# First normalised rows: ScalarE normalises, Pool halves, transposing DMAs of SP turn them; second ones halved by Pool ahead of its bookkeeping

## The chip, the cores and the metric
One core of a Trainium2 chip runs the kernel. The metric is device microseconds of that core, lower is better. Engines: PE (TensorE, matmuls), ACT (ScalarE), DVE (VectorE), POOL (GpSimd), SP (here it only issues DMAs). They run their own instruction streams in order and meet only at semaphores.

## The reference, cut to what matters
64 graphs of 128 nodes with 128 features each.

```python
x = x + gnn(layernorm(x), adj)      # gnn: two attention layers, 4 heads, masked by adj > 0
x = x + ffn(layernorm(x))           # ffn: 8 experts; per token the two best by the gate
# gnn: h0 = mha(n); h1 = mha([n, h0]); relu([n, h0, h1] @ Wout + bout)
# mha: softmax(where(adj > 0, q k^T / sqrt(d), -1e9)) v
# ffn: sum over the two chosen experts of gelu(t @ W1[e] + b1[e]) @ W2[e] + b2[e]
```

A choice of experts depends on small differences, so every product is made from halves: a value is split in an fp16 part ("hi") and the rest ("lo"), and a product is three matmuls (hi·hi, hi·lo, lo·hi).

## The kernel before, in words
A first stage makes the graph network and sends each token's row to a slot of its pair of experts in HBM; a second stage of 91 tiles of 128 slots makes the experts. The change touches the first stage only.

**Units and steps.** A unit is two graphs (256 tokens); there are 32. In step i each engine runs through its own written list of (work, lag) pairs (`ORDER` for PE, `ACT_ORDER`, `DVE_ORDER`, `POOL_ORDER`, `SP_ORDER`), and does the work named for unit i - lag; `steps` makes the streams from the lists. Works in `PAIRED` are done once for two units, so they fall in every second step. I call a step even when it holds `root2`, `norm2`, `ranks` and `book`, and odd when it holds `gate` and `slots`. Nothing else sets the order: an engine stands still at the first wait that isn't met.

**First normalised rows** (`rows_x`, lag 0, on POOL lag -1). The DVE has made mean and rstd of each row. Pool multiplies the unit's rows by rstd (L561), makes the mask from adj (L564), adds the shift (L567): xn, f32. PE turns xn with two transposing matmuls into PSUM bank V (L1061), ACT copies the bank to fp16 (L725, hi of xT), DVE subtracts (L873, lo). `qkv0` (L1076 to L1080 and L347) and, a step later, `qkv1` and then `output` read xT.

**Second normalised rows and the gate** (per pair of units). DVE's `residual` adds the network's output to x and aggregates its variance (mv, L939). Pool's `root2` makes root and shift from it (L588 to L597). ACT's `norm2` applies them (L768, xn2; the trace calls the tile xn too) and, later in its list, `high2` copies it to fp16 (L775). Pool's `low2` subtracts (L605); in Pool's list it stands behind `book`, some 25 small instructions that give the classes of tokens their slots, which wait for PE's `ranks` copied out by ACT (rk, L782). SP then issues four transposing DMAs, x2T<-pay (L432). In the next step PE's `gate` waits for them; the DVE's `choose` (L953 to L973: two best experts, their code, the membership matrix) waits for gate, and the DVE stands in order, with the maxima for the softmax (`scores0`, L898) and h0T (L879) behind `choose`. `ranks` of the same pair is a step later, `slots` on DVE and `scatter` on POOL (L656, four indirect DMAs) two.

**SP's queue.** SP issues all loads of x, adj and most weights first, then per step adj for a later unit (L397) and the turned second rows. ACT issues eight fills of the slots (blank, about 12 MB) in steps 2 to 5.

Of the kernel before, what the change touches and what calls it, by code (L numbers as in the profile page):

```python
# [11 lines left out]
F16 = mybir.dt.float16  # L12
# [20 lines left out]
ORDER = (("rows_x", 0), ("output", 3), ("sums0", 1), ("qkv0", 0), ("probs1", 2),  # L33
         ("rows_h0", 1), ("scores0", 0), ("gate", 4), ("ranks", 5), ("sums1", 2), ("qkv1", 1), ("rows_h1", 2),
         ("probs0", 0), ("scores1", 1))
PAIRED = ("gate", "ranks", "root2", "norm2", "high2", "low2", "slots", "book", "scatter")
# [3 lines left out]
ACT_ORDER = (("rows_x", 0), ("scores1", 2), ("qkv0", 0), ("probs1", 2), ("rows_h0", 1), ("norm2", 3), ("scores0", 0),  # L40
             ("ranks", 5), ("qkv1", 1), ("rows_h1", 2), ("high2", 3), ("probs0", 0))
DVE_ORDER = (("qkv1", 2), ("rows_h1", 3), ("probs0", 1), ("scores1", 2), ("rows_x", 0), ("output", 3),
             ("sums0", 1), ("qkv0", 0), ("probs1", 2), ("slots", 6), ("gate", 4), ("scores0", 0), ("rows_h0", 1), ("sums1", 2))
# [3 lines left out]
BANK = {"rows_x": "V", "rows_h0": "Q", "rows_h1": "X", "q0": "Q", "k0": "X", "q1": "O", "k1": "Q", "v0": "V",  # L47
# [3 lines left out]
HIGH = ("rows_x", "rows_h0", "rows_h1", "q0", "k0", "v0", "q1", "k1", "v1")  # L51
# [18 lines left out]
def gnn_moe_kernel(nc, x, adj, Wq0, bq0, Wk0, bk0, Wv0, bv0, Wq1, bq1, Wk1, bk1, Wv1, bv1,  # L70
# [33 lines left out]
    with ExitStack() as ctx:  # L104
# [6 lines left out]
        def sem(name):  # L111
            return ctx.enter_context(nc.semaphore(name))
# [93 lines left out]
        xn = ring(2, "xn", [P, U, D])  # L206
        xT = ring(4, "xT", [P, 2, TOK], F16)
# [39 lines left out]
        mask_set, xn_mul, xn_set = sem("mask_set"), sem("xn_mul"), sem("xn_set")  # L247
# [140 lines left out]
        with nc.Block() as block:  # L388

            @block.sync  # L390
            def _(sp):
# [42 lines left out]

                next_adjacency(2, 2)
                steps(SP_ORDER, {"rows_x": next_adjacency, "low2": turn_normalised})

# [19 lines left out]
            def _(pool):  # L457
# [94 lines left out]
                def rows_x(u, r):  # L552
# [30 lines left out]
                def root_again(u, r):  # L583
# [9 lines left out]
                    if j >= 1:  # L593
                        pool.wait_ge(hi2_set, j)
# [6 lines left out]
                def low_normalised(u, r):  # L601
# [46 lines left out]
                def scatter(u, r):  # L648
# [4 lines left out]
                    for b in range(G):  # L653
                        if j >= 1:
# [4 lines left out]
                rows_x(0, 0)  # L659
                steps(POOL_ORDER, {"rows_x": lambda u, r: u and rows_x(u, r), "root2": root_again,  # L660
                                   "low2": low_normalised, "book": book, "scatter": scatter},
# [14 lines left out]
            def _(act):  # L676
# [42 lines left out]

                def rows_hi(dst, bias, work, u):  # L720
# [580 lines left out]
```

## Time and profile before

| what | value |
|---|---|
| median of 3 runs | 841.42 us (840.2 to 843.09) |
| profiled execution | 841.12 us, its span 839.4 us |
| busy in the span | PE 565.1 (67%), DVE 544.4 (65%), ACT 463.0 (55%), POOL 429.2 (51%) |
| step cadence, middle of stage 1 | 13.45 us (even) and 24.18 us (odd) |
| second stage, from the table load on | 653.7 to the end, 185.7 us |
| DMA | 55.21 MB, 0.8 of the engines' time in the first 80 us, 0.0 to 0.1 up to 650 us |

No engine is busy for more than two thirds of the span, and the even steps are just over half as long as the odd ones. Such a profile is read by asking what each engine waits for in the long steps, not by the busiest engine.

### The profile page before, as it was taken

What the parts mean: (1) busy time and instruction counts of PE and PEld (TensorE: products, weight loads), DVE (VectorE), ACT (ScalarE), POOL (GpSimd) and SP (SyncE); (2) the same over time, 40 slices, a digit from 0 to 9 for tenths busy, and PEclk for the clock granted to TensorE, in tenths of its full rate; (3) what the DMA queues carried; (4) which work ended last, traced back from release to release, by engine and by line L of the source; (5) the groups of instructions that cost most, each with busy time, mean ns of one, the idle gap of its engine ahead of it and who ended that gap; (6) DMA issues with size and microseconds to landing.
All of it is one profiled execution on the core that took longest, in us unless ns stands there. A gap on an engine that the chain in (4) does not pass through costs nothing. (4 is left out here: it accounts for less than half of the span.)

```text
span 839.4 us, 22739 instructions
## 1 busy us (share of the span) xinstructions
PE 565.1 (67%) x8303; PEld 467.7 (56%) x8303; DVE 544.4 (65%) x1571; ACT 463.0 (55%) x1413; POOL 429.2 (51%) x867
## 2 busy tenths in 40 slices
PE   2898668595776859586675859586310588888883
PEld 1676556474564637465464647364210577777782
DVE  5798677685675767585675767575411377777772
ACT  4678557483655747374654738374310466666661
POOL 4325474844637263553727264452555256656663
PEclk9799788796978879696978879696755799999997
DMA  8888010101011010101101010101101344455430
GB/s 228 254 264 277 18 32 24 54 2 53 18 38 47 7 54 2 52 6 49 27 28 49 6 53 2 40 8 34 41 1 52 90 105 108 112 113 110 96 78 1
DMA packets 95438, 55.21 MB, mean 66 GB/s; under 512 B 49226, under 2 KB 91629, under 8 KB 95330
## 3 DMA queue, kind: packets, MB, share of 16 engines
q1 hardware_dynamic: 77138, 27.76, 14.8%
q0 software_dynamic: 5984, 13.13, 5.1%
q10 hardware_dynamic: 12208, 12.87, 4.6%
q8 instruction: 69, 1.13, 0.6%
q14 instruction: 39, 0.32, 0.1%
HBM read 17.78 MB, written 27.55 MB: 54 GB/s over the span
## 5 line engine op out<-in xcount | busy, mean ns | idle before, releaser
L749 ACT ACTIVATE pr<-bS,nmax 128x128 f32<-128x128 f32 x512 | 138.5, 379 | 167.9 <-DVE nmax L898 167.9
L669 POOL DMA_INDIRECT out<-ysum,rows x91 | 100.0, 1098 | 77.5 <-DVE ysum L1033 55.1
L588 POOL TENSOR_SCALAR ve<-mv 128x4 f32<-128x4 f32 x16 | 3.7, 233 | 178.5 <-DVE mv L939 178.5
L898 DVE TENSOR_REDUCE nmax<-bS 128x4 f32<-128x512 f32 x128 | 82.2, 683 | 11.5 <-PE bS L1109 11.3
L347 PE MATMUL bX<-wg_hi,x2T 128*128 128x8 f16 x128 | 7.7, 170 | 112.6 <-DMA x2T<-pay 109.4
L1138 PE MATMUL bT<-ident,pr 128*128 128x128 f32 x512 | 80.2, 307 | 4.3 <-ACT pr L749 4.2
L656 POOL DMA_INDIRECT slots<-pay,slot x64 | 64.4, 1007 | 19.7 <-issue 16.9
L1138 PEld LDWEIGHTS bT<-ident,pr 128*128 128x128 f32 x512 | 67.9, 161 | 6.2 <-ACT pr L749 6.0
L1020 DVE CAST staged<-staged 128x512 f16<-128x512 f32 x91 | 43.2, 475 | 43.1 <-ACT staged L815 39.2
L347 PEld LDWEIGHTS bX<-wg_hi,x2T 128*128 128x128 f16 x128 | 6.3, 104 | 115.4 <-DMA x2T<-pay 112.0
L953 DVE TENSOR_TENSOR gs<-bX,bg_bc 128x32 f32<-128x32 f32 x16 | 3.1, 192 | 97.2 <-PE bX L347 97.2
L1022 DVE TENSOR_TENSOR staged<-staged 128x512 f16<-128x512 f32 x91 | 63.0, 692 | 3.1
L865 DVE TENSOR_TENSOR pr0T_lo<-bT,pr0T_hi 128x512 f16<-128x512 f32 x64 | 42.4, 688 | 14.9 <-ACT pr0T_hi L717 14.8
L815 ACT ACTIVATE staged<-bQ,bcols 128x128 f32<-128x128 f32 x124 | 35.4, 368 | 20.0 <-PE bQ L347 18.3
L347 PE MATMUL bQ<-staged,experts 128*128 128x128 f16 x372 | 26.4, 222 | 29.3 <-issue 20.3
L815 ACT ACTIVATE staged<-bV,bcols 128x128 f32<-128x128 f32 x120 | 34.2, 367 | 20.8 <-PE bV L347 20.6
L815 ACT ACTIVATE staged<-bO,bcols 128x128 f32<-128x128 f32 x120 | 34.2, 368 | 19.3 <-PE bO L347 19.2
L347 PE MATMUL bV<-wa_hi,xT 128*128 128x128 f16 x256 | 43.8, 245 | 0.0
L865 DVE TENSOR_TENSOR pr1T_lo<-bT,pr1T_hi 128x512 f16<-128x512 f32 x64 | 41.4, 686 | 1.8 <-ACT pr1T_hi L717 1.7
L886 DVE SCALAR_TENSOR_TENSOR q1T<-bO,bcols,q1T 128x256 f16<-128x256 f32 x32 | 15.4, 482 | 41.7 <-ACT q1T L737 41.7
L1080 PE MATMUL bO<-h0T,wa_hi 128*128 128x256 f16 x32 | 10.6, 332 | 47.3 <-DVE h0T L879 47.3
L717 ACT ACTIVATE pr0T_hi<-bT 128x512 f16<-128x512 f32 x64 | 37.4, 637 | 9.0 <-PE bT L1138 9.0
(245 smaller groups left out, 2201.4 us busy)
## 6 DMA issues: line engine op xcount, KB each, us to landing
slots<-blank ACTq DMA_DIRECT2D x5, 1496.0 KB, 6.4
rows<-slots SPq DMA_DIRECT2D x22, 264.0 KB
slots<-blank ACTq DMA_DIRECT2D x3, 1632.0 KB, 10.9
adj<-in_adj SPq DMA_DIRECT2D x32, 128.0 KB, 2.1
xs<-in_x SPq DMA_DIRECT2D x7, 512.0 KB, 7.5
staged<-slots SPq DMA_TRANSPOSE x91
out<-ysum,rows POOLq DMA_INDIRECT x91, 2.4
staged<-in_L_ffn_W SPq DMA_DIRECT2D x1, 1024.0 KB
```

The lines of the kernel that those rows point to most:

```text
L347: last = nc.tensor.matmul(dst, a, b, start=(m == 0), stop=(m == len(terms) - 1))
L656: nc.gpsimd.indirect_dma_start(slots[:, :], bass.IndirectOffsetOnAxis(slot[j % 2][:, b:b + 1], 0), pay[j % PAYS][:, b, :], None).then_inc( ...
L669: nc.gpsimd.indirect_dma_start(flat, bass.IndirectOffsetOnAxis(rows[i // SET % SETS][:, i % SET, D:D + 1].bitcast(U32), 0), ysum[k][:, :], ...
L717: nc.scalar.activation(prT_hi[l][r][:, j, :, :].rearrange("p a b -> p (a b)"), bT[j][:, :], ACT.Copy).then_inc(T_hi[j], 1)
L749: last = nc.scalar.activation(pr[l][r][:, j, a, :], bS[j][:, a * T:(a + 1) * T], ACT.Exp, bias=nmax[l][r][:, j, a:a + 1])
L815: last = nc.scalar.activation(hg[i % 2][:, q, :], bH[i % 3][:, q * SLOTS:(q + 1) * SLOTS], ACT.Gelu, bias=bcols_b[:, bass.ds(at + 4 * (6 + ...
L865: nc.vector.tensor_tensor(prT_lo[l][r][:, j, :, :].rearrange("p a b -> p (a b)"), bT[j][:, :], prT_hi[l][r][:, j, :, :].rearrange("p a b - ...
L886: nc.vector.scalar_tensor_tensor(out=dst[l][r][:, 1, :], in0=bank_of(f)[:, 0:TOK], scalar=bias[l], in1=dst[l][r][:, 0, :], op0=ALU.add, op ...
L898: nc.vector.tensor_reduce(nmax[l][r][:, j, :], bS[j][:, :].rearrange("p (a k) -> p a k", k=T), axis=AX.X, op=ALU.max, negate=True).then_in ...
L1020: nc.vector.tensor_copy(hg_hi[i % HIDDEN][:, :, :], hg[i % 2][:, :, :]).then_inc(H_hi, 1)
L1022: nc.vector.tensor_tensor(hg_lo[i % HIDDEN][:, :, :].rearrange("p c t -> p (c t)"), hg[i % 2][:, :, :].rearrange("p c t -> p (c t)"), hg_h ...
L1138: last = nc.tensor.transpose(bT[j][:, a * T:(a + 1) * T], pr[l][r][:, j, a, :], ident[:, :])
```

## The change: what it does
- `rows_x` is gone from PE, and with it the use of bank V by it, ACT's copy and DVE's subtraction. ACT's new `xn` (lag -1) normalises each graph's rows in one activation with scale rstd and bias nmr. Pool's `rows_x` becomes `mask` (as before) and `halves_x`: a cast of xn to fp16 and a subtraction, both into xp. SP's new `turn_x` issues two transposing DMAs per unit, xT<-xp.
- `high2` is gone from ACT; Pool's `halves2` casts and subtracts, and stands right behind `root2`, ahead of `book`.
- The DVE's `choose` ends behind the indices; the rest (`class`: code and membership) stands at the end of the step.
- The DVE's row statistics for the second part come before its steps instead of inside step 0; ACT's layer-1 weights come right behind its first normalisation.

```diff
-POOL_ORDER = (("rows_x", -1), ("root2", 3), ("book", 5), ("low2", 3), ("scatter", 6))
-SP_ORDER = (("rows_x", -3), ("low2", 3))
+POOL_ORDER = (("mask", -1), ("halves_x", -1), ("root2", 3), ("halves2", 3), ("book", 5), ("scatter", 6))
+SP_ORDER = (("adj", -3), ("turn_x", -1), ("halves2", 3))
...
+                def turn_x(u, r):
+                    sp.wait_ge(xlo_set, u + 1)
+                    if u >= 4:
+                        sp.wait_ge(fill[BANK["output"]], n("output", u - 4) + 1)
+                    for g in range(U):
+                        sp.dma_start_transpose(xT[r][:, :, g * T:(g + 1) * T],
+                                               xp[r][:, g, :, :].rearrange("p a d -> p (a d)")).then_inc(xT_in[u % 2], 16)
                 next_adjacency(2, 2)
+                turn_x(0, 0)
...
+                def halves_x(u, r):
+                    pool.wait_ge(xn_set, u + 1)
+                    if u >= 2:
+                        pool.wait_ge(xT_in[u % 2], 16 * U * (u // 2))
+                    nc.gpsimd.tensor_copy(xp[r][:, :, 0, :], xn[r][:, :, :]).then_inc(xhi_set, 1)
+                    pool.wait_ge(xhi_set, u + 1)
+                    nc.gpsimd.tensor_tensor(xp[r][:, :, 1, :], xn[r][:, :, :], xp[r][:, :, 0, :],
+                                            ALU.subtract).then_inc(xlo_set, 1)
...
+                def halve_normalised(u, r):
                     j = u // 2
                     k = j % PAYS
+                    pool.wait_ge(xn2_set, j + 1)
+                    nc.gpsimd.tensor_copy(pay_part(k, 0), xn2[:, :, :]).then_inc(hi2_set, 1)
...
+                def normalise_x(u, r):
+                    act.wait_ge(ln_ready, 1 + sum((u + 1) * U > end for end in LN_ENDS))
+                    if u >= 2:
+                        act.wait_ge(xlo_set, u - 1)
+                    for g in range(U):
+                        b = u * U + g
+                        last = nc.scalar.activation(xn[r][:, g, :], xs[:, b, :], ACT.Identity, bias=nmr[:, b:b + 1],
+                                                    scale=rstd[:, b:b + 1])
+                    last.then_inc(xn_set, 1)
+                    if u == 0:
+                        layer_1_weights()
+                        layer_norm_root(act, 1)
...
+                def classify(u, r):
+                    j = u // 2
+                    dve.wait_ge(top_step, TOP_STEPS * j + 2)
+                    then_top(j, 3, nc.vector.tensor_copy(topf[:, :, :], topi[:, :, 0:2]))
...
+                    if l == 0:
+                        pe.wait_ge(xT_in[u % 2], 16 * U * (u // 2 + 1))
```

What stands in SP's stream at the start, before: the last loads (W2 into staged), then adj for six units, then the first turned second rows.

```order
L418 DMA staged<-in_L_ffn_W 128x8x256
L419 DMA staged<-in_L_ffn_W 128x16x128
L397 DMA adj<-in_adj 128x2x128 x6
L432 DMA_TRANSPOSE x2T<-pay 128x2x128 x4
L397 DMA adj<-in_adj 128x2x128 x2
```

And after, in the same place, with the turned rows of units 0, 1, 2 and so on between the adj loads:

```order
L421 DMA staged<-in_L_ffn_W 128x8x256
L422 DMA staged<-in_L_ffn_W 128x16x128
L400 DMA adj<-in_adj 128x2x128
L443 DMA_TRANSPOSE xT<-xp 128x2x128 x2
L400 DMA adj<-in_adj 128x2x128
L443 DMA_TRANSPOSE xT<-xp 128x2x128 x2
```

The first rows that PE needs are now turned by a DMA that SP issues behind all its loads.

Pool in an even step of the middle, before: from the end of `book` over `low2` (pay<-xn,pay) to the next unit's rows and the scatter.

```order
L645 TENSOR_TENSOR room<-grow,need 128x28
L646 TENSOR_TENSOR end_at<-end_at,lift 128x28
L605 TENSOR_TENSOR pay<-xn,pay 128x4x128
L561 TENSOR_TENSOR xn<-xs,rstd 128x256
L564 TENSOR_SCALAR mask<-adj 128x256
L567 TENSOR_TENSOR xn<-xn,nmr 128x256
L656 DMA slots<-pay,slot 11648x272 x4
```

After: the cast and the subtraction of pay follow the end of `root2` (shift, IOTA), and `book` begins behind them.

```order
L605 TENSOR_SCALAR shift<-shift 128x4
L606 IOTA pay 128x4
L613 CAST pay<-xn 128x4x128
L615 TENSOR_TENSOR pay<-xn,pay 128x4x128
L628 CAST pay<-ab 128x4x2
L632 COPY scan<-scan 128x1
```

Both halves of the second rows have moved from behind some 25 instructions to ahead of them.

The DVE in an odd step, before: behind the indices (topi) the code and membership, then the maxima of `scores0`.

```order
L963 MAX_INDEX topi<-top,gs 128x8 x4
L965 CAST topf<-topi 128x8
L967 TENSOR_TENSOR ab<-topf 128x4
L968 TENSOR_TENSOR ab<-topf 128x4
L969 SCALAR_TENSOR_TENSOR code<-ab 128x4
L973 TENSOR_TENSOR member<-pair_codes,code 128x112
L898 TENSOR_REDUCE nmax_1<-bS 128x4 x2
L879 SCALAR_TENSOR_TENSOR h0T<-bQ,bcols,h0T 128x256
```

After, in the same place:

```order
L968 MAX_INDEX topi<-top,gs 128x8 x4
L904 TENSOR_REDUCE nmax_1<-bS 128x4 x2
L884 SCALAR_TENSOR_TENSOR h0T<-bQ,bcols,h0T 128x256
L920 RECIPROCAL rden_1<-bV 128x8
L922 TENSOR_TENSOR hn_1<-bV,rden_1 128x256
L974 CAST topf<-topi 128x8
L976 TENSOR_TENSOR ab<-topf 128x4
L977 TENSOR_TENSOR ab<-topf 128x4
L978 SCALAR_TENSOR_TENSOR code<-ab 128x4
L982 TENSOR_TENSOR member<-pair_codes,code 128x112
```

Five instructions have moved from ahead of the maxima to behind h0T and the normalisation of layer 1's sums.

## Rows read from the trace of the kernel before
**Rows 1.** A stretch of the span: length, busy (instructions) per engine, clock, DMA share, GB/s.

```profile
75.50:582.50 507.00, 357.05 (x5013) 280.83 (x5011) 341.81 (x1024) 292.56 (x865) 263.48 (x587) 0.81 0.13 34
```

**Rows 2.** The same view of one even and one odd step.

```profile
394.86:408.31 13.45, 12.05 (x191) 9.83 (x192) 10.62 (x26) 11.78 (x36) 5.75 (x21) 1.00 0.01 2
408.31:432.49 24.18, 14.31 (x185) 10.93 (x183) 14.32 (x50) 9.74 (x29) 13.16 (x24) 0.72 0.17 46
```

**Rows 3.** Waits of the whole span: waiting and waited for, us in total, times, longest.

```profile
DVE gs L953 <- PE bX L347: 97.2, 16, 8.4
```

**Rows 4.** Timeline of PE: the end of an odd step's scores0, then its gate.

```profile
413.69 0.51 PE L1109 MATMUL bS<-k0T,q0T 32*128 32x128 f16 x12 [0.18 <-PE bS L1109]
420.61 0.19 PE L347 MATMUL bX<-wg_hi,x2T 128*128 128x8 f16 x1 [6.41 <-DMA x2T<-pay]
```

**Rows 5.** Timeline of POOL in the even step: root2, book, low2.

```profile
397.71 0.23 POOL L588 TENSOR_SCALAR ve<-mv 128x4 f32<-128x4 f32 x1 [11.96 <-DVE mv L939]
...
404.77 0.18 POOL L622 COPY scan<-scan 128x1 f32<-128x1 f32 x1 [3.71 <-ACT rk L782]
...
412.26 1.15 POOL L605 TENSOR_TENSOR pay<-xn,pay 128x512 f16<-128x512 f32 x1
```

**Rows 6.** Timeline of ACT in that step: norm2, exponentials, high2.

```profile
400.84 1.65 ACT L768 ACTIVATE xn<-pay,shift,root 128x128 f32<-128x128 f32 x4 [0.74 <-POOL shift L597]
402.39 2.13 ACT L749 ACTIVATE pr<-bS,nmax 128x128 f32<-128x128 f32 x8
...
405.89 0.70 ACT L775 ACTIVATE pay<-xn 128x512 f16<-128x512 f32 x1
```

**Rows 7.** Timeline of SP: the first four transposing DMAs, and four of the middle.

```profile
74.81 9.16 SPq L432 DMA_TRANSPOSE x2T<-pay  x4
...
413.44 6.01 SPq L432 DMA_TRANSPOSE x2T<-pay  x4
```

**Rows 8.** Timeline of DVE: maxima of the even step; choose and maxima of the odd.

```profile
400.78 1.29 DVE L898 TENSOR_REDUCE nmax<-bS 128x4 f32<-128x512 f32 x2 [0.21 <-PE bS L1109]
...
421.13 0.19 DVE L953 TENSOR_TENSOR gs<-bX,bg_bc 128x32 f32<-128x32 f32 x1 [6.43 <-PE bX L347]
...
422.69 0.17 DVE L965 CAST topf<-topi 128x8 f32<-128x8 uint32 x1
...
423.97 1.28 DVE L898 TENSOR_REDUCE nmax<-bS 128x4 f32<-128x512 f32 x2
```

**Rows 9.** Costs on POOL: mask and a cast (timeline), the scatter (page).

```profile
11.00 1.07 POOL L564 TENSOR_SCALAR mask<-adj 128x256 bf16<-128x256 int32 x1
...
37.31 0.29 POOL L503 CAST bout_part<-bout_bc 128x128 bf16<-128x128 f32 x1
...
L656 POOL DMA_INDIRECT slots<-pay,slot x64 | 64.4, 1007 | 19.7 <-issue 16.9
```

**Rows 10.** By tile, Pool's subtraction: duration ns min/median/max, first and last start.

```profile
L605 POOL TENSOR_TENSOR pay<-xn,pay x16: 1152/1155/1157, 73.6 to 627.1; 128x512 f16<-128x512 f32 x16
```

**Rows 11.** Timelines at the start: PE, ACT, SP, POOL.

```profile
11.04 0.37 PE L1076 MATMUL bQ<-xT,wa_hi 128*128 128x256 f16 x1 [0.63 <-ACT xT L725]
...
15.94 0.45 ACT L737 ACTIVATE q0T<-bQ,bcols 128x256 f16<-128x256 f32 x1
...
22.47 12.50 SPq L397 DMA_DIRECT2D adj<-in_adj  x3
...
32.82 0.61 POOL L561 TENSOR_TENSOR xn<-xs,rstd 128x256 f32<-128x256 f32 x1 [17.57 <-DMA adj<-in_adj]
```

**Rows 12.** Timelines at the end of stage 1: POOL and DVE.

```profile
614.63 0.23 POOL L588 TENSOR_SCALAR ve<-mv 128x4 f32<-128x4 f32 x1 [10.59 <-DVE mv L939]
...
627.11 1.15 POOL L605 TENSOR_TENSOR pay<-xn,pay 128x512 f16<-128x512 f32 x1
...
635.60 0.19 DVE L953 TENSOR_TENSOR gs<-bX,bg_bc 128x32 f32<-128x32 f32 x1 [8.45 <-PE bX L347]
...
637.75 0.29 POOL L618 CAST pay<-ab 128x8 int32<-128x8 f32 x1 [4.38 <-DVE code L969]
```

More of the change, by code:

```diff
@@ L27 @@
 MASKED = -(2.0 ** 100)
-ORDER = (("rows_x", 0), ("output", 3), ("sums0", 1), ("qkv0", 0), ("probs1", 2),
+ORDER = (("output", 3), ("sums0", 1), ("qkv0", 0), ("probs1", 2),
          ("rows_h0", 1), ("scores0", 0), ("gate", 4), ("ranks", 5), ("sums1", 2), ("qkv1", 1), ("rows_h1", 2),
          ("probs0", 0), ("scores1", 1))
-PAIRED = ("gate", "ranks", "root2", "norm2", "high2", "low2", "slots", "book", "scatter")
+PAIRED = ("gate", "class", "ranks", "root2", "norm2", "halves2", "slots", "book", "scatter")
 LAST = 6
[L40 to L43, printed above, removed]
-POOL_ORDER = (("rows_x", -1), ("root2", 3), ("book", 5), ("low2", 3), ("scatter", 6))
-SP_ORDER = (("rows_x", -3), ("low2", 3))
-BANK = {"rows_x": "V", "rows_h0": "Q", "rows_h1": "X", "q0": "Q", "k0": "X", "q1": "O", "k1": "Q", "v0": "V",
+ACT_ORDER = (("xn", -1), ("scores1", 2), ("qkv0", 0), ("probs1", 2), ("rows_h0", 1), ("norm2", 3), ("scores0", 0),
+             ("ranks", 5), ("qkv1", 1), ("rows_h1", 2), ("probs0", 0))
+DVE_ORDER = (("qkv1", 2), ("rows_h1", 3), ("probs0", 1), ("scores1", 2), ("output", 3),
+             ("sums0", 1), ("qkv0", 0), ("probs1", 2), ("slots", 6), ("gate", 4), ("scores0", 0), ("rows_h0", 1), ("sums1", 2),
+             ("class", 4))
+POOL_ORDER = (("mask", -1), ("halves_x", -1), ("root2", 3), ("halves2", 3), ("book", 5), ("scatter", 6))
+SP_ORDER = (("adj", -3), ("turn_x", -1), ("halves2", 3))
+BANK = {"rows_h0": "Q", "rows_h1": "X", "q0": "Q", "k0": "X", "q1": "O", "k1": "Q", "v0": "V",
         "v1": "V", "output": "X", "sums0": "O", "sums1": "V", "scores0": "S", "scores1": "S", "probs0": "T",
         "probs1": "T", "gate": "X", "ranks": "X"}
-HIGH = ("rows_x", "rows_h0", "rows_h1", "q0", "k0", "v0", "q1", "k1", "v1")
+HIGH = ("rows_h0", "rows_h1", "q0", "k0", "v0", "q1", "k1", "v1")
 def due(work, u, units):
@@ L433, in turn_normalised @@
                                                pay[j % PAYS][:, b, 0:D].bitcast(F16)).then_inc(x2T_in[j % 2], 16)
+                def turn_x(u, r):
[5 more added lines that the diff above has]
+                                               xp[r][:, g, :, :].rearrange("p a d -> p (a d)")).then_inc(xT_in[u % 2], 16)
                 next_adjacency(2, 2)
-                steps(SP_ORDER, {"rows_x": next_adjacency, "low2": turn_normalised})
+                turn_x(0, 0)
+                steps(SP_ORDER, {"adj": next_adjacency, "turn_x": lambda u, r: u and turn_x(u, r), "halves2": turn_normalised})
                 for b in range(G):
@@ L657, in scatter @@
                                                      pay[j % PAYS][:, b, :], None).then_inc(scattered[b], 16)
-                rows_x(0, 0)
-                steps(POOL_ORDER, {"rows_x": lambda u, r: u and rows_x(u, r), "root2": root_again,
-                                   "low2": low_normalised, "book": book, "scatter": scatter},
+                mask(0, 0)
+                halves_x(0, 0)
+                steps(POOL_ORDER, {"mask": lambda u, r: u and mask(u, r), "halves_x": lambda u, r: u and halves_x(u, r), "root2": root_again,
+                                   "halves2": halve_normalised, "book": book, "scatter": scatter},
                       {1: layer_1_weights, 2: lambda: (constants(), split_bout()), 4: low_gate, 5: split_b2,
```

73 lines of the change are left out of this document (22 added, 51 removed).

## The prediction
> **What bounds the kernel now.** I read the page first: no engine is busy for more than 67% of the span, so waits decide. Then the stretches: from the first `output` of PE at 75.5 us to the one at 582.5 us lie 507.0 us with a mean granted clock of 0.81 [rows 1]. These are 27 steps; the 14 gates of pairs 0 to 13 fall in them. One even and one odd step, cut at the DVE's maxima of `scores1` (call that moment T), show two different machines [rows 2]: the even step takes 13.45 us, PE is busy for 12.05 of them at clock 1.00, ACT for 11.78. The odd one takes 24.18 us, PE is busy for 14.31 and the clock is at 0.72 on average, that is, part of it at 1.2 GHz, after PE has stood still. A pair is 37.63 us, and 13.5 pairs are 508, which is the stretch.
>
> What the odd step waits for is in the list of waits and in PE's timeline: `scores0` ends at 414.2, the gate begins at 420.61, released by the DMAs of x2T [rows 4]; the DVE, which has `choose` ahead of the maxima, waits with it, 97.2 us in 16 times [rows 3]. The maxima follow at 423.97 only, 15.66 us after T, where the even step has them 400.78 - 394.86 = 5.92 after T [rows 8]. So the loop that ends last is: mv, `root2`, `norm2`, (Pool in `book`), `low2`, four transposing DMAs, gate, `choose`, maxima. Its times from mv (Pool's first instruction, 397.71): ACT's `norm2` begins at +3.13 and is done at +4.78 [rows 6]; then nothing is missing but the two halves, yet Pool is given to `book`, waits for rk until 404.77, and gets to the subtraction at 412.26, +14.55 [rows 5]. It is done at 413.41; SP issues the four DMAs from 413.44 to 419.45 [rows 7], and the gate begins 7.2 us behind the subtraction.
>
> **The second rows: the gain.** `halves2` stands ahead of `book`. Its cast of 512 columns isn't in the trace; the nearest row is a cast of 128 columns at 0.29 [rows 9]. Linear scaling gives 1.16, a fixed part less; no less than 0.29. I take 0.6, as the subtraction of 512 columns, which reads two inputs, takes 1.155 [rows 10]. Then both halves are done at +4.78 + 0.1 + 0.6 + 0.1 + 1.16 = +6.75, and the four DMAs, by the same 7.2, have landed at about +14. The gate's place on PE is at +16.5 (414.2 - 397.71), so it no longer waits, with some 2.3 us to spare, less what `turn_x` takes: its two DMAs of that step are issued when PE's `output` is filled, before mv, and at 1.5 us each (6.01 / 4) are out of SP's way by +3.
>
> What is late next in the odd step? The gate, begun at 414.2, gives `choose` its bank 0.52 us later (421.13 - 420.61), at T + 6.4, and by then the DVE's `slots` is over too; `choose` down to the indices takes 422.69 - 421.13 = 1.55 us (before, 2.84 up to the maxima). So the maxima begin at T + 7.95 instead of T + 15.66. The second half of the step, maxima to next T, was 8.52 in the odd step (432.49 - 423.97) at the low clock, 7.53 in the even. Without the idle stretch I expect the high clock; the odd step has neither `norm2` ahead of its exponentials (402.39 - 400.78 = 1.61 us from maxima to exponentials, where 0.7 is enough) nor `high2`. The DVE's `class`, 1.3 us, fills time in which the DVE waits for ACT's q1. Bounds 6.1 (ACT alone) and 8.5 (clock stays low); I take 6.8. Odd step: 7.95 + 6.8 = 14.7.
>
> The even step loses `high2` ahead of ACT's copies of the turned probabilities (0.52, from 405.89 to the next start at 406.41) and little else; PE is 90% busy in it. 12.8 instead of 13.45, bounds 12.4 and 13.45.
>
> Pair 27.5 against 37.63. Over the stretch: 14 x 14.7 + 13 x 12.8 = 372.2 against 507.0, **-134.8**.
>
> **The first rows: moved, at nearly nothing in the middle.** PE loses two transposes per unit, ACT a copy of 0.4 and the DVE a subtraction of 0.4; ACT gains two activations of 0.41 (1.65 / 4, [rows 6]), which stand ahead of the exponentials, where ACT waits for maxima anyway. Pool loses a multiplication and an addition of 0.61 each and gains a cast (0.3 to 0.6) and a subtraction of about 0.6: even. The path of xT becomes long: xn, halves, two DMAs of 1.5 us and 1.2 to land, some 4.3 us. In the middle it is covered, since it is begun a step ahead. The worst case is the unit whose halves stand behind `book`: Pool ends `book` at about +14.5, then mask (1.07 and a gap, [rows 9]) and halves 1.2 give +16.9, landed at +21.2; PE needs it near +26.5 (mv of the next even step at +27.5). 5 us to spare.
>
> The Trainium skill speaks against this move: VectorE: DVE Perf Modes, "The three transpose paths", has 390 ns for a 128x128 transpose on TensorE and 1309 ns on the DMA crossbar, and its rules tell to use TensorE where PSUM will do. The trace agrees on the order of size. By that rule a unit would lose some 2 us; with the cover above, nothing.
>
> Pool's whole round per pair: 6.75 to the second halves, `book` 7.4 (404.77 to 412.2), two masks and halves 4.7, scatter (64.4 + 19.7) / 16 = 5.3 [rows 9], in sum 24.2 and with waits perhaps 25.4. It fits in 27.5, but barely. In steps 5 to 9 Pool also splits b2 and expert weights, 4.6 us per pair more for two pairs: 30 against 27.5, **+5**.
>
> **The first rows at the start: the loss.** Before, PE begins unit 0 at 11.04. Now SP issues its DMAs behind all loads. adj of unit 2 is issued at 22.47 and its landing lets Pool go at 32.82 [rows 11]: a latency of 10.3 us behind the loads. The first xT stands right behind that adj in the same queue; landed at 33.3 at best, 34.5 with its own 1.2; 38 if the queue blocks as for adj (three took 12.5 us). I take 34.5, a shift of 23.5. One part comes back: in step 0 ACT made q0T only at 15.94, behind its weights and the root, where PE needs about a microsecond from 11.04 on to fill the bank; that work is now done while everybody waits, -3.9. Net **+19.5**, bounds +8 (the DMA goes its own way past the loads) and +25. The early steps themselves, (75.5 - 11.04) / 5 = 12.9 us each, don't shrink: they are light, and the length of their chain sets them.
>
> **The end of stage 1.** For pair 15 mv is at 614.63 and the subtraction done at 628.26 [rows 12], now at 614.63 + 6.75 = 621.4, so gate and class come 6.9 earlier; pair 14's gate by the same count some 6.5, since PE reaches its place a little later. But Pool's `book` of pair 14 now comes behind the halves and ends at 621.4 + 7.4 = 628.8, its scatter at 634.1, and only then `book` 15 begins, which before had its first instruction at 637.75 and waited a little more for ranks: 4.8 of the 6.9 are left. **-11.3** together. The second stage is untouched.
>
> **Sum.** 841.1 - 134.8 + 5 + 19.5 - 11.3 = 719.5, from the profiled execution's 841.12, which is within 0.3 us of the median of 841.42. I predict **719**.
>
> **Rivals.**
> 1. *The step is longer: Pool or the clock bounds it.* For it: Pool's 25.4 of 27.5, and one late `root2` holds ACT's in-order `norm2` and with it the exponentials; PE still stands for about 2.5 us at h0T in odd steps, and in the odd step before the clock was low after a stop of 6.4 us. Pair at 29.5 to 31: 13.5 x 2 to 3.5 = +27 to +47, 746 to 766. Against: only small waits remain. The Trainium skill, GPSIMD Engine Reference, "Key points", says Pool shares SBUF interfaces with VectorE and contends with two-input DVE instructions; the subtraction's 1152 to 1157 ns in 16 runs show none of it.
> 2. *The gate still waits.* 8 transposing DMAs per pair instead of 4; the first four, under the fills, took 9.16 us instead of 6.01 [rows 7]. If they land twice as late everywhere (14.4), x2T is there at +21.2, 4.7 behind the gate's place, and the clock falls with it: odd step near 21, 14 x 6.5 = +91, 810. Against: in the middle the DMA engines are busy for 0.01 to 0.17 [rows 2].
> 3. *Shorter.* DVE and ACT have 24.9 and 21.5 us of work in a pair [rows 2]; if the second halves of both steps come to the even step's bound, the pair is 26 and the time 699, and less if the start is cheap (688).
> 4. *Slower than before.* The place is PE's wait for xT ahead of `qkv0`, in every step, since SP in order has the second rows' DMAs and Pool's `book` ahead of them. Price: from +26.5 of landing on, each us late is a us per pair. To eat 122 us the pair must be 36.6, landing at +35.6 instead of +21.2, or a path of 18.7 us instead of 4.3. Beyond that it is slower; at 24 us, 841 + 13.5 x 5.3 = 912. The traces show 9.2 at worst.
> 5. *It doesn't do what it says*, the gate's wait being set by something else that comes last then (rk, ranks). The order shows no such wait ahead of the gate.
>
> **How the numbers follow.** Forecast (pair 26.8 to 28.8, 705 to 735) 0.50; shorter 0.17; rival 1, 0.20; rival 2, 0.08; slower 0.03; within 0.3% of before 0.02 (0.3%, 2.5 us, is about what a measurement of this kernel can tell). Faster by more than 0.3%: 0.95, same 0.02, slower 0.03. The range, until a tenth is left out at either side: 694 to 756; it takes in the start's bounds and the odd step's 6.1 to 8.5 (14 x 1.7 = 24 up).
>
> **What would show it.** Right: no wait of `gs` on the gate beyond 1 us in the middle; odd steps near 14.7 and even near 12.8 between maxima of `scores1`; the clock near 1.0 from 100 us on; PE's first `qkv0` near 34.5 with a wait for the DMA of xT; Pool with under 3 us idle per pair. Wrong: a standing wait of PE for xT or x2T, ACT waiting for Pool's shift by more than 1 us, a pair above 29, a start before 25 or after 40.

## The result, and the profile after

The changed kernel takes **737.1 us** (median of 4 runs, 736.15 to 737.35) against 840.8 us for the kernel before on the same chip: a ratio of 0.876, with a 95% interval of 0.874 to 0.879. It is faster by 104 us; the forecast was 719, the range 694 to 756. Below, "the span" is that of the profiled execution, 735.5 us (before, 839.4).

Five stretches of the changed kernel, columns as in [rows 1]. They are: up to the second bank of `qkv0` of unit 0, up to the first `output` of the 27 steps, those 27 steps, the rest of the first stage, and the second stage:

```profile
0.00:34.09 34.09, 0.89 (x5) 0.62 (x6) 6.19 (x39) 6.36 (x15) 9.16 (x18) 1.00 0.91 239
34.09:99.34 65.25, 51.25 (x672) 37.28 (x671) 54.39 (x145) 48.78 (x138) 24.44 (x75) 0.98 0.67 200
99.34:490.79 391.45, 331.83 (x4961) 266.75 (x4959) 323.68 (x997) 293.76 (x874) 261.18 (x594) 0.91 0.18 49
490.79:550.01 59.22, 16.64 (x243) 13.20 (x240) 19.36 (x85) 12.62 (x37) 40.18 (x106) 0.63 0.13 38
550.01:735.50 185.49, 137.60 (x2366) 133.73 (x2366) 123.13 (x274) 105.07 (x365) 100.16 (x91) 0.95 0.41 90
```

The third line answers [rows 1]: 391.45 us instead of 507.0, at a mean clock of 0.91 instead of 0.81. The ledger against the kernel before is:

| part | before | after | difference | forecast |
|---|---|---|---|---|
| up to the first `output` of the 27 steps | 75.5 | 99.3 | +23.8 | +19.5 |
| the 27 steps | 507.0 | 391.45 | -115.6 | -129.8 |
| the rest of the first stage | 71.2 | 59.2 | -12.0 | -11.3 |
| second stage | 185.7 | 185.5 | -0.2 | 0 |

In the middle Pool now halves the second rows ahead of `book`; the timeline of POOL in the changed kernel, to be laid beside [rows 5]:

```profile
322.89 0.23 POOL L598 TENSOR_SCALAR ve<-mv 128x4 f32<-128x4 f32 x1 [1.88 <-DVE mv L945]
...
327.74 0.61 POOL L613 CAST pay<-xn 128x512 f16<-128x512 f32 x1 [1.65 <-ACT xn L786]
328.43 1.16 POOL L615 TENSOR_TENSOR pay<-xn,pay 128x512 f16<-128x512 f32 x1
...
329.96 0.18 POOL L632 COPY scan<-scan 128x1 f32<-128x1 f32 x1 [0.23 <-ACT rk L795]
```

The cast took 0.61 us (I had taken 0.6), and both halves are done at 329.59, 6.70 us behind mv; 6.75 was forecast, 15.70 it was before. The wait for rk, 3.71 us in [rows 5], is 0.23 here: the work ahead of `book` fills it. The waits of the changed kernel over the whole span:

```profile
ACT pr L767 <- DVE nmax L904: 88.4, 48, 5.4
PE bO L1093 <- DVE h0T L884: 38.0, 31, 3.1
PE bQ L1089 <- DMA xT<-xp: 26.7, 1, 26.7
PE bX L350 <- DMA x2T<-pay: 15.2, 2, 13.3
```

The columns are those of [rows 3]. The last two lines tell that both sets of transposing DMAs are hidden but for the start and the end: PE waits for xT once, at the start, and for x2T in two gates only (one under the fills, one at the end, 13.3 us), where it had waited in 15 of its 16 gates. The DVE's wait of 97.2 us for the gate [rows 3] is gone. What stays with PE is the second line, its wait for `h0T`.

Where the remaining time of an odd step goes is seen in stretches cut at the DVE's maxima, in the changed kernel, columns as above: the first half of one odd step, its second half, the second half of two other odd steps, and an even step.

```profile
333.00:340.88 7.88, 6.95 (x132) 5.63 (x130) 7.32 (x33) 4.51 (x14) 6.84 (x19) 1.00 0.15 36
340.88:348.53 7.65, 5.75 (x56) 4.72 (x57) 6.06 (x17) 5.67 (x16) 4.39 (x6) 0.78 0.35 109
369.08:376.42 7.34, 5.44 (x56) 4.32 (x57) 6.06 (x18) 5.51 (x16) 4.40 (x6) 0.77 0.37 114
311.60:320.33 8.73, 6.84 (x56) 5.32 (x57) 6.20 (x17) 5.83 (x16) 4.72 (x6) 0.61 0.30 94
320.33:333.00 12.67, 11.42 (x183) 9.10 (x184) 10.26 (x26) 11.48 (x35) 7.83 (x22) 1.00 0.12 24
```

The first half lasts 7.88 us, as forecast (7.95). The second was forecast at 6.8 and takes 7.3 to 8.7. It is longest where the clock is lowest: with 56 matmuls each time, 7.34 us at 0.77 and 8.73 us at 0.61. (The one at 0.78 takes 7.65, so the clock isn't all of it.) The beginning of such a second half, timeline of PE in the changed kernel:

```profile
342.60 0.28 PE L1093 MATMUL bO<-h0T,wa_hi 128*128 128x256 f16 x1 [2.15 <-DVE h0T L884]
342.72 0.27 PE L1089 MATMUL bQ<-xT,wa_hi 128*128 128x256 f16 x1
342.83 0.36 PE L1090 MATMUL bQ<-xT,wa_lo 128*128 128x256 f16 x1
342.98 0.42 PE L1093 MATMUL bQ<-xT,wa_hi 128*128 128x256 f16 x1
343.20 0.42 PE L1089 MATMUL bQ<-h0T,wa_hi 128*128 128x256 f16 x1
```

PE stood for 2.15 us until the DVE's `h0T`; it resumes at 0.27 us a matmul and 0.4 us later is at 0.42, the lower level (1.2 GHz). And what the DVE did in those 2.15 us, timeline of DVE in the changed kernel:

```profile
339.22 0.17 DVE L998 CAST slot<-slot_f 128x4 uint32<-128x4 f32 x1
339.31 0.19 DVE L958 TENSOR_TENSOR gs<-bX,bg_bc 128x32 f32<-128x32 f32 x1
...
340.81 0.16 DVE L968 FIND_INDEX8 topi<-top,gs 128x8 uint32<-128x8 f32 x1
340.88 1.27 DVE L904 TENSOR_REDUCE nmax<-bS 128x4 f32<-128x512 f32 x2
342.07 0.48 DVE L884 SCALAR_TENSOR_TENSOR h0T<-bQ,bcols,h0T 128x256 f16<-128x256 f32 x1
```

`gs` no longer waits for the gate, but `choose` still stands ahead of the maxima and of `h0T`, and its 1.57 us (339.31 to 340.88) are the larger part of PE's stop. That is the theory for the 14 us too many in the middle: **the odd step is long because of this stop and of the clock that falls behind it**. The rivals are that Pool's tightness or the extra transposing DMAs lengthen it. For the +4.3 us too much at the start another reason is needed.

### The profile page after: what moved, and what is told of

It reads as the page before. It is cut to its first block and busy times, and to the rows that moved or that the text cites. A ratio compares the mean times of both kernels' runs of the same rounds, so it can differ in the third digit from the quotient of the medians.

```text
span 735.5 us, 22671 instructions
## 1 busy us (share of the span) xinstructions
PE 538.2 (73%) x8239; PEld 451.6 (61%) x8239; DVE 526.8 (72%) x1539; ACT 466.6 (63%) x1429; POOL 435.1 (59%) x883
## 5 line engine op out<-in xcount | busy, mean ns | idle before, releaser
L1151 PE MATMUL bT<-ident,pr 128*128 128x128 f32 x512 | 76.3, 295 | 5.8 <-ACT pr L767 5.7
L1151 PEld LDWEIGHTS bT<-ident,pr 128*128 128x128 f32 x512 | 63.7, 154 | 9.0 <-ACT pr L767 8.4
L576 POOL CAST xp<-xn 128x256 f16<-128x256 f32 x32 | 13.7, 429 | 79.7 <-ACT xn L737 78.8
L569 POOL TENSOR_SCALAR mask<-adj 128x256 bf16<-128x256 int32 x32 | 34.6, 1081 | 21.2 <-DMA adj<-in_adj 18.8
L350 PEld LDWEIGHTS bQ<-staged,experts 128*128 x372 | 22.4, 99 | 33.0 <-issue 33.0
L1122 PEld LDWEIGHTS bS<-k1T,q1T 32*128 32x128 f16 x768 | 22.9, 93 | 31.9 <-issue 15.8
L1122 PE MATMUL bS<-k1T,q1T 32*128 32x128 f16 x768 | 33.6, 218 | 11.5 <-DVE k1T L892 5.7
L892 DVE SCALAR_TENSOR_TENSOR q0T<-bQ,bcols,q0T 128x256 f16<-128x256 f32 x32 | 15.5, 484 | 35.8 <-ACT q0T L755 35.8
L1111 PE MATMUL bS<-mask,ident_b 128*128 128x512 bf16 x128 | 41.0, 404 | 0.0
```

The source lines that it names most:

```text
L350: last = nc.tensor.matmul(dst, a, b, start=(m == 0), stop=(m == len(terms) - 1))
L1111: nc.tensor.matmul(bS[j][:, :], ident_b[:, :], mask_b[r][:, :, :].rearrange("p u k -> p (u k)").unsqueeze(1) .broadcast_to([P, 2, TOK]), s ...
L1122: last = nc.tensor.matmul(bS[j][:, a * T:(a + 1) * T], qT[l][r][hs, qh, ts], kT[l][r][hs, kh, ts], start=False, stop=(qh, kh) == (1, 0) an ...
L1151: last = nc.tensor.transpose(bT[j][:, a * T:(a + 1) * T], pr[l][r][:, j, a, :], ident[:, :])
```

## Experiments

The kernel before ran beside them at 841.08, 840.83 and 841.66 us in three groups.

### Only the second rows

`second_only` is the kernel before with the second part of the change alone: Pool takes over ACT's `high2`, ahead of `book`. `choose` stays whole. The edit's main lines:

```diff
-PAIRED = ("gate", "ranks", "root2", "norm2", "high2", "low2", ...)
+PAIRED = ("gate", "ranks", "root2", "norm2", "low2", ...)
-POOL_ORDER = (("rows_x", -1), ("root2", 3), ("book", 5), ("low2", 3), ("scatter", 6))
+POOL_ORDER = (("rows_x", -1), ("root2", 3), ("low2", 3), ("book", 5), ("scatter", 6))
```

> The kernel before with one part of the change: the second rows' two halves on Pool ahead of its bookkeeping; the first rows stay on PE, ACT and DVE, and the DVE's choose stays whole. Theory (nearly the whole gain is the gate's wait; the first rows' move costs 19 to 24 us at the start and is even in the middle): no wait at the gate, odd steps 1.3 us longer than the changed kernel's for the choose in one piece, all steps 0.3 longer for the DVE's subtraction, start 19 us earlier: 737 + 14 x 1.6 + 13 x 0.3 - 19 = about 744. Rival (taking two transposes and a bank off PE shortens the steps by itself): a pair stays 2 us or more longer than that, 770 to 790.

Measured: 742.6 us, ratio 0.883 (0.881 to 0.885). Its middle pair, even step and odd step between two `output`s:

```profile
310.71:323.56 12.85, 11.45 (x185) 9.25 (x182) 10.43 (x27) 11.05 (x34) 7.18 (x21) 1.00 0.06 12
323.56:341.42 17.86, 14.17 (x191) 11.32 (x189) 14.16 (x50) 9.96 (x29) 12.37 (x24) 0.81 0.19 56
```

So this part alone gives 98.5 of the 104 us. The rest of the change (first rows, and `class` split off) takes about 23 us from the 27 steps (414.4 here, 391.45 there) and loses 20.8 at the start (first `output` of the 27 steps at 78.5 here, 99.3 there): little is left of it, 5.5 us between the two medians.

### Both halves behind the bookkeeping

```diff
-POOL_ORDER = (("mask", -1), ("halves_x", -1), ("root2", 3), ("halves2", 3), ("book", 5), ("scatter", 6))
+POOL_ORDER = (("mask", -1), ("halves_x", -1), ("root2", 3), ("book", 5), ("halves2", 3), ("scatter", 6))
```

> The changed kernel, with one entry of Pool's list moved: both halves of the second rows behind the bookkeeping instead of ahead of it. Theory: PE waits for x2T by some 6 to 7 us again in each odd step, the clock falls with it, odd steps near 23.5: 737 + 14 x 7.3 = about 838, with the DVE waiting at gs some 90 us in all. Rival (the gain lies in the DVE's and ACT's relief): under 780.

Measured: 841.85 us, ratio 1.0004 (0.999 to 1.002). PE waits for x2T again, in one of its gates (timeline of PE in this kernel):

```profile
321.71 0.19 PE L350 MATMUL bX<-wg_hi,x2T 128*128 128x8 f16 x1 [7.14 <-DMA x2T<-pay]
```

Swapping two entries of one table gives the whole gain back. That isn't because the rest does nothing: the 27 steps take 481.8 us here (101.0 to 582.8), 25 less than before the change, and the start loses the same 25 (first `output` of the 27 steps at 101.0 instead of 75.5). The order alone is worth the other 90 of the 115.6 us that the change wins in the 27 steps (481.8 against 391.45).

### `choose` behind `sums1`

The DVE's `choose` loses its place ahead of the maxima; nothing else is changed.

```diff
-             ("sums0", 1), ("qkv0", 0), ("probs1", 2), ("slots", 6), ("gate", 4), ("scores0", 0), ("rows_h0", 1), ("sums1", 2),
-             ("class", 4))
+             ("sums0", 1), ("qkv0", 0), ("probs1", 2), ("slots", 6), ("scores0", 0), ("rows_h0", 1), ("sums1", 2), ("gate", 4),
+             ("class", 4))
```

> The changed kernel, with the DVE's choose behind the maxima, h0T and the sums of layer 1, directly ahead of class. Theory (the second half of the odd step is longer than forecast because PE stops 2.15 us at h0T behind choose, and the clock falls to 1.2 GHz behind that stop): PE's stop in odd steps falls under 0.5 us, the granted clock of the middle rises from 0.91 to 0.98 or more, odd steps 14.8 instead of 16.2: 737 - 14 x 1.4 = about 717. Rival (the DVE's own work of choose and class, 2.9 us, is the cause, wherever it stands): q1 and k1 come late instead, 730 to 742.

Measured: 704.6 us, ratio 0.838 (0.835 to 0.842), 12 better than expected. An odd and an even step of the middle, in this kernel, and below them PE's stop for `h0T` in that odd step (its timeline):

```profile
288.09:301.06 12.97, 11.32 (x190) 9.08 (x187) 12.24 (x48) 9.96 (x31) 10.95 (x23) 1.00 0.37 70
301.06:314.17 13.11, 11.60 (x183) 8.91 (x181) 10.71 (x27) 11.30 (x35) 8.46 (x24) 1.00 0.16 37
```

```profile
296.30 0.28 PE L1093 MATMUL bO<-h0T,wa_hi 128*128 128x256 f16 x1 [0.58 <-DVE h0T L884]
```

The stop is 0.58 us instead of 2.15, the clock 1.00, the odd step 12.97 instead of 15.3 to 16.7. Pool has the same work as in the changed kernel (19.4 us busy of this pair's 26.1), and as many transposing DMAs run: both rivals fall, since a pair 2.4 us shorter leaves them room.

### The clock by itself

`warm` leaves the order of the changed kernel as it is and lets PE issue 30 matmuls of 128x128 into unused columns while it waits for `h0T` in odd steps. They write to the bank in which q1 is still being summed, so this kernel's q1, and what follows from it, isn't to be used; its time is read only for the clock.

```diff
+                            if newest and u % 2 == 0 and u >= 4:
+                                for _ in range(30):
+                                    nc.tensor.matmul(bank_of(f)[:, 384:512], wa_hi[:, 0, 0, :], wa_hi[:, 0, 0, :],
+                                                     start=True, stop=True, skip_group_check=True)
                             if newest:
                                 pe.wait_ge(empty[BANK[rows_work]], n(rows_work, u) + 1)
```

> The changed kernel, with 30 matmuls of 128 columns put into PE's stop at h0T in the odd steps, into columns of the bank that nobody reads; their results are thrown away. Nothing else moves. Theory (the clock falls because PE stands for 2.15 us there, and the slow matmuls behind it lengthen the second half of the odd step from 7.0 to 7.3 to 8.7 us): the granted clock of the middle rises above 0.96, odd steps go from 16.2 to 15.2 or less: about 723. Rival (the clock follows nothing in that stop, or its level there has no cover to lose): 735 to 742.

Measured: 711.8 us, ratio 0.847 (0.845 to 0.849). An odd and an even step of this kernel:

```profile
345.59:359.59 14.00, 12.84 (x220) 10.81 (x217) 13.10 (x49) 9.92 (x31) 11.37 (x23) 1.00 0.27 71
359.59:372.16 12.57, 11.21 (x183) 9.01 (x181) 10.16 (x26) 11.38 (x36) 8.04 (x23) 1.00 0.15 33
```

The odd steps of the middle are all 14.0 now; in the changed kernel they cycle through 15.3, 15.6 and 16.7 (mean 15.9). PE still gets `h0T` as late as before, but it is busy in the meantime and the clock stays at 1.00. So the fall of the clock costs 1.9 us in each odd step, 24.6 us over the 27 steps (366.8 against 391.45), and no instruction was removed to win it. `choose` ahead of the maxima costs 1.03 beyond that (14.00 to 12.97), of which the even step gives 0.54 back (12.57 to 13.11).

### `class` directly behind `choose`

The opposite direction: the DVE computes the classes ahead of the maxima too, as before the change.

```diff
-             ("sums0", 1), ("qkv0", 0), ("probs1", 2), ("slots", 6), ("gate", 4), ("scores0", 0), ("rows_h0", 1), ("sums1", 2),
-             ("class", 4))
+             ("sums0", 1), ("qkv0", 0), ("probs1", 2), ("slots", 6), ("gate", 4), ("class", 4), ("scores0", 0), ("rows_h0", 1), ("sums1", 2))
```

> The changed kernel, with the DVE's class directly behind choose, as in the kernel before. Theory (it stands in the loop there): the maxima of the odd steps 1.3 us later, 14 x 1.3 = 18, and PE's stop at h0T longer, 755 to 760. Rival (ACT or PE bounds the odd step and the DVE's 1.3 us is covered): 737 to 741.

Measured: 755.9 us, ratio 0.899 (0.897 to 0.901), odd steps of 16.4 to 17.9. That is 18.8 us more than the changed kernel. Beside `second_only` (17.86, `choose` also whole and early) it shows where most of the 23 us in the 27 steps came from that `second_only` lacks: 16.5 from `class` leaving that place (407.9 against 391.45), and 6.4 from the first rows (414.4 against 407.9).

### The start

`first_early` issues the first two transposing DMAs ahead of the last six loads of x instead of behind all loads.

```diff
+                turn_x(0, 0)
                 for k in range(2, XCH):
                     x_chunk(k)
...
                 next_adjacency(2, 2)
-                turn_x(0, 0)
```

> The changed kernel, with the transposing DMAs of unit 0 issued by SP ahead of the last six loads of x and the loads of the expert weights. Theory (PE's first start is late only because these DMAs stand behind some 6 MB of loads in SP's queue): PE begins at 14 to 18 instead of 34 us; unit 1 and the adj of unit 2 still stand behind the loads (33 us), so 10 to 18 us are won: 719 to 727. Rival (SP's wait for Pool's halves holds the loads back, and what is won at unit 0 is lost by unit 2): 735 to 740.

Measured: 728.7 us, ratio 0.866 (0.863 to 0.869); 8.4 us less. PE's first product with xT in this kernel and in the changed one (timelines of PE):

```profile
13.33 0.37 PE L1089 MATMUL bQ<-xT,wa_hi 128*128 128x256 f16 x1 [6.25 <-DMA xT<-xp]
```

```profile
33.49 0.37 PE L1089 MATMUL bQ<-xT,wa_hi 128*128 128x256 f16 x1 [26.66 <-DMA xT<-xp]
```

Starting 20.2 us earlier wins 8.4, because unit 1's xT still stands behind the loads and PE waits 12.8 us for it. That the first is late by its place in SP's order is seen in the changed kernel's SP timeline, to be laid beside [rows 11]; Pool had its halves ready at 9.24:

```profile
22.82 5.68 SPq L400 DMA_DIRECT2D adj<-in_adj  x1
28.54 2.58 SPq L443 DMA_TRANSPOSE xT<-xp  x2
```

### Step 4, and what the DVE met there

The step before the 27 is 18.7 us long instead of 13.9. Two engines of the changed kernel in it, DVE and then POOL (timelines):

```profile
91.44 1.05 DVE L368 TENSOR_TENSOR sa<-st 128x48 f32<-128x48 f32 x1
92.42 0.23 DVE L369 TENSOR_TENSOR nmr<-st 128x48 f32<-128x48 f32 x1
92.68 2.02 DVE L370 SCALAR_TENSOR_TENSOR sbb<-sa 128x48 f32<-128x48 f32 x1
94.74 1.06 DVE L372 SCALAR_TENSOR_TENSOR sbb<-st,sbb 128x48 f32<-128x48 f32 x1
95.83 1.06 DVE L374 SCALAR_TENSOR_TENSOR sa<-st,sbb 128x48 f32<-128x48 f32 x1
```

```profile
91.37 1.03 POOL L549 CAST b_part<-b_f 65x1024 bf16<-65x1024 f32 x1
92.47 2.16 POOL L551 TENSOR_TENSOR b_rest<-b_f,b_part 65x1024 f32<-65x1024 f32 x1
94.70 1.03 POOL L554 CAST b_part<-b_rest 65x1024 bf16<-65x1024 f32 x1
95.80 1.03 POOL L556 COPY experts<-b_part 1x1024 bf16<-1x1024 bf16 x1
```

Four of the five small DVE instructions end within 0.1 us of the end of a Pool instruction: 92.49 and 92.40, 94.70 and 94.63, 95.80 and 95.73, 96.89 and 96.83. `b2_early` moves Pool's `split_b2` out of this place:

```diff
-                      {1: layer_1_weights, 2: lambda: (constants(), split_bout()), 4: low_gate, 5: split_b2,
+                      {1: layer_1_weights, 2: lambda: (constants(), split_bout()), 4: low_gate, 3: split_b2,
```

> The changed kernel, with Pool's splitting of b2 in step 3, where Pool waits 10 us, instead of step 5. Theory (the DVE's five sums of the row statistics, 0.2 us each alone, took 1.05 to 2.02 us beside Pool's splitting in step 4 to 5, each ending with an instruction of Pool): they take 0.2 us again, the step of 18.7 us falls to 13.3, the one behind it by about 1: 730 to 732. Rival (the step is long by the DMA traffic of the blank fills, which are at 0.9 to 0.99 of the engines' time then): unchanged, 736 to 738.

Measured: 735.2 us, ratio 0.874 (0.873 to 0.876), which can't be told from the changed kernel's 0.876 (0.874 to 0.879). The DVE's sums in this kernel, the first and the last of them:

```profile
91.74 0.25 DVE L368 TENSOR_TENSOR sa<-st 128x48 f32<-128x48 f32 x1
...
92.69 0.23 DVE L374 SCALAR_TENSOR_TENSOR sa<-st,sbb 128x48 f32<-128x48 f32 x1
```

They take 0.21 to 0.25 again, and step 4 is 13.93 instead of 18.71. So what held the DVE there was Pool's `split_b2`, and not the fills, which run as before. But the time is not won: step 5 takes 20.86 instead of 16.81. PE comes to the first gate sooner and stands there for 3.82 us, while the four transposing DMAs of x2T land late under the blank fills (the trace gives "issue" as what ended the wait, and up to 8.9 us from the issue of such a DMA to its landing, where 2.4 is the median, so this last step is read, not shown).

### Twice the transposing DMAs of the first rows

Each xT pair of DMAs is preceded by the same pair into a spare tile.

```diff
+                    for g in range(U):
+                        sp.dma_start_transpose(xT_spare[u % 2][:, :, g * T:(g + 1) * T],
+                                               xp[r][:, g, :, :].rearrange("p a d -> p (a d)")).then_inc(xT_in[u % 2], 16)
```

> The changed kernel, with each unit's two transposing DMAs of the first rows issued twice, first into a spare tile; Pool and PE wait for all four. Theory (the path of xT has 5 us of cover in the middle, the two more DMAs take 2.5): only the start is later by 2.5 us, 738 to 741. Rival (SP's queue or the DMA engines are near their limit and x2T or xT comes late in each pair): 750 or more.

Measured: 743.3 us, ratio 0.884 (0.882 to 0.886), 6.2 slower than the changed kernel, slightly beyond the expectation. The middle doesn't feel it: even steps 12.57, odd 15.3 to 16.8 as before. Besides 1.3 us at the start, there is one wait under the fills (timeline of PE in this kernel), in a step 5.6 us longer:

```profile
89.19 0.39 PE L1095 MATMUL bQ<-xT,wa_hi 128*128 128x256 f16 x1 [5.39 <-DMA xT<-xp]
```

So the path of xT has its cover in the middle, and none while the fills run.

### All three edits, and the first rows left on TensorE

`all3` is the changed kernel with the edits of `choose_late`, `first_early` and `b2_early` together. `second_late` is `second_only` with `choose` split and placed as in `choose_late`; the first rows stay with TensorE as before the change.

```diff
-PAIRED = ("gate", "ranks", "root2", ...)
+PAIRED = ("gate", "class", "ranks", "root2", ...)
-             ... ("probs1", 2), ("slots", 6), ("gate", 4), ("scores0", 0), ("rows_h0", 1), ("sums1", 2))
+             ... ("probs1", 2), ("slots", 6), ("scores0", 0), ("rows_h0", 1), ("sums1", 2), ("gate", 4),
+             ("class", 4))
```

> The changed kernel with three edits together: choose behind sums1, the first transposing DMAs issued ahead of the last six loads of x, split_b2 two steps earlier. If they add (36.8 less -> 704.6, then 8.4 and 1.5 less): 694.7, range 691 to 699. If a shorter start only makes the first gate wait longer for its four DMAs under the blank fills, as splitting b2 early did, the start's 8.4 is partly given back: 699 to 704. The gate's first wait (15.2 us with the next in the changed kernel) would then be above 20.

> The first normalised rows stay on TensorE as in the kernel before; only the second ones are halved by Pool ahead of book, and choose and class stand behind sums1 on the DVE. It asks what the move of the first rows is worth once choose is late. With choose early the kernel with the second part alone had a pair of 17.85 + 12.85 = 30.7, against 28.9 with both parts: 1.8 us a pair for the first part, against 20.8 us lost at the start (first output of step 5 at 78.5 instead of 99.3). Theory A: that 1.8 was clock time, since h0T came later behind the extra DVE and ACT work of the first rows; with choose late no stop of PE is long, the clock stays at 1.00, and the pair is 26.1 + 0.3 to 0.5: time 704.6 - 20.8 + 13.5 x 0.4 = 689 (686 to 695). Rival B: the first rows' work costs DVE, ACT and PE their 1.8 us a pair whatever the clock: 704.6 - 20.8 + 24 = 708 (703 to 712).

Measured: `all3` 697.3 us, ratio 0.829 (0.827 to 0.830); `second_late` **689.3 us**, ratio 0.820 (0.818 to 0.821), the best of all. The sum of the three edits would have been 694.7, with a range of 691 to 699: they add but for 2.6 us. In `all3` the first `output` of the 27 steps comes 11.9 us earlier than in `choose_late` (86.35, 98.21), but step 5 is 3.1 longer (16.93, 13.85) and PE stands 2.84 us ahead of the first gate, as in `b2_early`. The gate waits of 15 us that its expectation wanted to see above 20 stay at 15.1.

`second_late`, up to the 27 steps, those, and an odd and an even step of the middle:

```profile
0.00:79.45 79.45, 52.48 (x688) 38.73 (x688) 62.72 (x190) 50.67 (x144) 34.13 (x93) 0.96 0.84 256
79.45:441.81 362.36, 319.13 (x5011) 254.26 (x5010) 321.54 (x1022) 279.91 (x851) 264.59 (x594) 0.98 0.16 44
296.99:309.96 12.97, 11.57 (x191) 9.37 (x189) 12.55 (x49) 9.40 (x29) 10.96 (x23) 1.00 0.21 65
309.96:323.40 13.44, 11.80 (x185) 9.17 (x182) 11.02 (x28) 11.10 (x34) 8.56 (x23) 1.00 0.09 21
```

`choose_late` has 98.21 and 359.73 in the places of the first two, and 12.97 and 13.11 for the steps. With `choose` late, moving the first rows off TensorE is worth 0.33 us a pair in the middle, 2.6 us over the 27 steps with the early ones, and costs 18.8 at the start: a net loss of 15.3 us (704.6 against 689.3). Even `all3`, which repairs part of the start, is 7.9 us slower than `second_late`. Theory A of that expectation holds, and its rival, 1.8 us a pair whatever the clock, falls; but the expectation laid those 1.8 us at the first rows' door, where by `class_early` they are chiefly those of `class`. For what bounds this kernel next, look at the odd step first: the DVE is busy for 12.55 of 12.97 us. No run here tests it.

## Why the prediction was right, and where not

**The second rows: right.** The cast's duration (0.61 for 0.6), the halves' end (mv + 6.70 for 6.75), no gate wait in the middle, the first half of the odd step (7.88 for 7.95) came out as worked out; `behind_book` shows that without the order on Pool nothing of the gain is left, `second_only` that the order with Pool's cast brings 98.5 us by itself.

**The second half of the odd step: the term that was mis-sized.** I wrote "Without the idle stretch I expect the high clock" and took 6.8 us within bounds of 6.1 and 8.5. It measures 7.3 to 8.7. An odd step is 15.9 in the middle instead of 14.7, 14 x 1.2 = 17 us in all (cut at PE's `output`s; cut at the maxima, as the forecast has it, an odd step is 0.1 shorter and an even one 0.1 longer, and a pair is the same). The stretch of idleness at the gate went, but PE's 2.15 us stop for `h0T` stayed, and behind it the clock falls to 1.2 GHz. Rival 1 had named that stop, and I had priced it with Pool's tightness in one sum, at 29.5 to 31 us a pair. The mechanism was its, the size between: 28.5 in the middle. `warm` puts the clock's share at 25 us, `choose_late` the whole at 32.5. The stop was in the trace of the kernel before (2.85 us in the odd step of [rows 2]); a forecast should have asked what shortens it, rather than let it stand beside an assumed clock of 1.00.

**The even step** is 12.57 in the middle for a forecast of 12.8, -3 us over 13.

**Pool's burden in steps 5 to 9:** forecast +5. Those five steps sum to 77.7 us in the changed kernel, against 3 x 15.9 + 2 x 12.57 = 72.8 for five like the middle ones: +4.9. The size is right, but that is in part luck, because it doesn't come as worked out. The prediction let Pool's own round outlast the pair; what the trace shows in steps 7 and 9 is Pool holding the DVE. One of the DVE's instructions takes 1.25 us beside a subtraction for the expert weights, where it takes 0.27 in the middle (timelines of DVE and POOL in the changed kernel, step 7):

```profile
136.01 1.25 DVE L990 TENSOR_TENSOR picked<-place,member 128x112 f32<-128x112 f32 x1
135.98 1.16 POOL L539 TENSOR_TENSOR experts<-staged,experts 128x512 bf16<-128x512 f32 x1
```

It stands ahead of `choose`, and PE's stop for `h0T` is 3.1 us in these two steps instead of 2.15. In step 5 the first gate waits 1.9 us under the fills besides; no run here divides the 4.9 us among the causes.

**The start:** forecast +19.5, measured +23.8. The first xT was there at 33.49 instead of 34.5, `qkv0` of unit 0 began 22.4 later than before instead of 23.5, and with the easier step 0 the shift up to step 4 is 19.0 (`output` at 80.63 instead of 61.59), near the 19.5 forecast. Then step 4 adds 4.8, which no step of the working had: with `low2` ahead, Pool begins `split_b2` just when the DVE forms its sums, and the DVE is held. It comes from the second part of the change (`second_only` has a step 4 of 18.13 too), so to the first rows the start costs some 19 to 21 us.

**Contention of Pool and DVE.** I cited the Trainium skill's contention between the two and dismissed it, since Pool's subtraction is steady at 1152 to 1157 ns. That asked the wrong engine: it is the DVE's duration that grows, by 0.8 to 1.8 us an instruction. The Trainium skill, SBUF — State Buffer, "SBUF: two separate sides", says that the port pair which the two share is an exclusive lock, held for a whole instruction, and that a DVE instruction with two SBUF inputs needs it against a Pool instruction that reads SBUF. The ends of the DVE's rows above, at the ends of Pool's, agree with it, and so does the one that escaped (`nmr`, begun at 92.42, 0.05 ahead of Pool's 92.47). `b2_early` shows that Pool's instructions are the cause; that a port is the reason is the Trainium skill's word, and no run here separates it from another.

**The first rows in the middle** were forecast to cost and bring nearly nothing, with some 5 us to spare for xT. That holds: no wait for xT in the middle, none even with the DMAs doubled. The rivals of a late gate (810) and of a late xT (912) are out; `turn_twice` shows that they had no hold in the middle.

**The rule against the move.** The Trainium skill, VectorE: DVE Perf Modes, "Rules for kernel authors", tells to transpose 128x128 on TensorE where the result may lie in PSUM. By my count the move would have cost nothing beyond the start, and that is what the runs show; but the start alone makes the rule right here: the kernel that keeps the first transposes on TensorE is 15.3 us faster than the one that doesn't.

**The end of the stage** came to -12.0 for -11.3.

In sum: +4.3 at the start, +14.2 in the 27 steps and -0.7 at the end bring 719.5 to 737.3.

## What to carry to other kernels

When a wait that idles TensorE is removed, list the next stops of TensorE in the same step and what each does to the granted clock; a stop of 2 us that hardly counted beside one of 6 becomes the costly one, and moving 1.6 us of another engine's work behind it was worth 32 us here. Split a change into its parts before keeping it: one swap in Pool's order brought the gain, while the offload to DMAs that came with it costs 15 us once `choose` is put right, by its late start (8 with the first DMAs and `split_b2` moved earlier as well). And where two engines share a port, look for the price in the durations of both.

## What the runs showed that I had not expected

- Matmuls that do nothing but keep TensorE busy during a stop of 2 us won 25 us of 737. `h0T` came as late as before; odd steps went from a mean of 15.9 to 14.0.
- In the stop that was read closely the clock falls not at the stop but after it: the first two matmuls behind it took 0.28 and 0.27 us, the fourth 0.42. The fall meets the steps in a cycle of three (15.3, 15.6, 16.7), with mean clocks of 0.77, 0.78 and 0.61 in the second halves read above.
- DVE instructions of 128x48 elements took 1.05 to 2.02 us instead of 0.21 to 0.25 beside Pool instructions on 65 or even one partition (1x1024).
- Transposing DMAs land 2.4 us after issue at the median, but up to 8.9 us under the blank fills, where the issue of one of them takes SP up to 2.9 to 3.4 us instead of 1.25. Both the first gate and a doubled xT felt it, nothing later did.
